# Dense stretches of a graph network, worked in groups of 512 nodes

## What was changed

Every dense stretch becomes one software pipeline over 13 groups of four windows (the last has one). In a slot each engine works on groups of different age: TensorE transposes four windows into one bank and multiplies them into another, ScalarE evicts with one instruction a group, VectorE adds the residual with an accumulated row sum, ScalarE squares (with the mean as bias, and an accumulated sum), takes the root and applies the scale. ScalarE's first copy of each window (`xb`) is gone, and so are the bias products with one row (L441). Tables and the output are stored by group. The bias of layer 0 is added inside the adjacency pass, `tmp`'s load from the second table and the small vectors are issued earlier, the batch norm's two sums are waited for in quarters, and work over 50 windows is now over 49. Buffers of one stage (`turned_rows`, `spent`) lie in tiles that are idle there.

```diff
+CB = 12
+NQ = -(-NB // 4)
...
+        def four(k):
+            return range(4 * k, min(4 * k + 4, NB))
+        def of(k):
+            return slice(4 * k, min(4 * k + 4, NB))
+        def slots(stages):
+            for n in range(NQ + max(lag for lag, _ in stages)):
+                for lag, f in stages:
+                    if 0 <= n - lag < NQ:
+                        f(n - lag)
+        def order(start, **lags):
+            at, count = {}, start
+            for n in range(NQ + max(lags.values())):
+                for name, lag in lags.items():
+                    if 0 <= n - lag < NQ:
+                        count += 1
+                        at[name, n - lag] = count
+            return at
+        turn_at = order(NQ, first=0, second=4)
+        prod_at = order(NQ, first=1, second=5)
+        mean_at = order(3 * NQ, first=1, second=4)
+        var_at = order(2 + 3 * NQ, first=2, second=5)
+        scale_at = order(3 * NQ, first=3, second=6)
+        def turned_rows(k, other=0):
+            if other:
+                return (zt, oht)[k % 2][:].rearrange("p a e -> p (a e)")
+            return oh[:, 2 * (k % 2):2 * (k % 2) + 2].rearrange("p a u e -> p (a u e)")
+        def turn_pe(t, k, bank):
+            for j, w in enumerate(four(k)):
+                last = nc.tensor.transpose(ps[:, bank, j * P:j * P + P], t[:, w, 0:D], ident[:])
+            return last
+        def product_pe(turned, k, bank, weights):
+            for j, w in enumerate(four(k)):
+                last = nc.tensor.matmul(ps[:, bank, j * D:j * D + D], turned[:, j * P:j * P + P], weights, start=True, stop=True)
+            return last
+        def turned_act(k, bank, turned):
+            n = len(four(k)) * P
+            return nc.scalar.activation(turned[:, 0:n], ps[:, bank, 0:n], ACT.Copy)
+        def squares_act(act, k, at, scratch):
+            act.wait_ge(s_mean, at)
+            for j, w in enumerate(four(k)):
+                n = (k % 2 * 4 + j) * D
+                last = nc.scalar.activation(scratch[:, n:n + D], x[:, w, :], ACT.Square, bias=st[:, 1, w:w + 1], accum_out=st[:, 2, w:w + 1])
+            last.then_inc(s_ssq, 1)
+        def root_act(act, k, at):
+            act.wait_ge(s_sq, at)
+            nc.scalar.activation(st[:, 3, of(k)], st[:, 2, of(k)], ACT.Sqrt).then_inc(s_sd, 1)
+        def norm_act(act, k, at):
+            act.wait_ge(s_scale, at)
+            for w in four(k):
+                last = nc.scalar.activation(x[:, w, :], x[:, w, :], ACT.Identity, bias=st[:, 1, w:w + 1], scale=st[:, 0, w:w + 1])
+            last.then_inc(s_norm, 1)
+        def wide_of(k, bank):
+            n = len(four(k)) * D
+            return ps[:, bank, 0:n].rearrange("p (w f) -> p w f", f=D)
+        def means_dve(k):
+            nc.vector.tensor_scalar(st[:, 1, of(k)], st[:, 0, of(k)], -1.0 / D, None, ALU.mult).then_inc(s_mean, 1)
+        def variance_dve(dve, k, at):
+            dve.wait_ge(s_ssq, at)
+            nc.vector.tensor_scalar(st[:, 2, of(k)], st[:, 2, of(k)], 1.0 / D, EPS, ALU.mult, ALU.add).then_inc(s_sq, 1)
+        def scales_dve(dve, k, at, link):
+            dve.wait_ge(s_sd, at)
+            link(nc.vector.reciprocal(st[:, 0, of(k)], st[:, 3, of(k)]))
+            nc.vector.tensor_tensor(st[:, 1, of(k)], st[:, 1, of(k)], st[:, 0, of(k)], ALU.mult).then_inc(s_scale, 1)
...
                     if layer == 1 and h == 0:
-                        sp.wait_ge(s_ready, at_stage["l1_rows"])
-                        sp.dma_start(ntab(tab1), tabx).then_inc(s_tab, 16)
+                        for k in range(NQ):
+                            sp.wait_ge(s_trow, k + 1)
+                            sp.dma_start(ntab(tab1)[:, of(k), :], tabx[:, of(k), :]).then_inc(s_tab, 16)
                     adjacency(layer, h)
...
-            sp.wait_ge(s_ready, at_stage["l2_left"])
-            sp.dma_start(ntab(tab2), left).then_inc(s_tab, 16)
+            for k in range(NQ):
+                sp.wait_ge(s_trow, NQ + k + 1)
+                sp.dma_start(ntab(tab2)[:, of(k), :], left[:, of(k), :]).then_inc(s_tab, 16)
...
+            sp.wait_ge(f_exp, NP)
+            sp.dma_start(tmp[:, 0:NB, :], ntab(tab2)[:, 0:NB, 0:D]).then_inc(s_tab, 16)
             sp.wait_ge(s_ready, at_stage["l2_sums_done"])
-            sp.dma_start(tmp, ntab(tab2)[:, :, 0:D]).then_inc(s_tab, 16)
-            for n, name in enumerate(("L2_gnn_conv_bias", "L2_gnn_bn_gamma")):
+            sp.dma_start(bc[:, 1, :], a["L3_gnn_b1"].partition_broadcast(P)).then_inc(s_vec, 16)
+            sp.wait_ge(s_ready, at_stage["l2_norm"])
+            for n, name in ((2, "L3_gnn_b2"), (3, "L3_gnn_gamma"), (4, "L3_gnn_beta")):
                 sp.dma_start(bc[:, n, :], a[name].partition_broadcast(P)).then_inc(s_vec, 16)
-            sp.wait_ge(s_ready, at_stage["l2_conv_bias_used"])
-            sp.dma_start(bc[:, 0, :], a["L2_gnn_bn_beta"].partition_broadcast(P)).then_inc(s_vec, 16)
+            for k in range(NQ):
+                sp.wait_ge(s_pe, prod_at["second", k])
+                sp.dma_start(ntab(tab3)[:, of(k), :], xr[:, of(k), :]).then_inc(s_tab, 16)
...
+            for k in range(NQ):
+                sp.wait_ge(s_norm, scale_at["second", k])
+                if k < NQ - 1:
+                    sp.dma_start(out[4 * k * P:4 * k * P + 4 * P, :].rearrange("(w p) f -> p w f", p=P), x[:, of(k), :]).then_inc(s_done, 16)
+                else:
+                    sp.dma_start(out[FULL * P:N, :], x[0:REST, FULL, :]).then_inc(s_done, 16)
+            sp.wait_ge(s_done, 16 * NQ)
...
+            def turned_hidden(k):
+                act.wait_ge(s_pt, turn_at["first", k])
+                if k >= 2:
+                    act.wait_ge(s_pm, prod_at["first", k - 2])
+                turned_act(k, k % 2, turned_rows(k)).then_inc(s_pa, 1)
+            def turned_table(k):
+                act.wait_ge(s_pt, turn_at["second", k])
+                if k >= 2:
+                    act.wait_ge(s_pm, prod_at["second", k - 2])
+                turned_act(k, 6 + k % 2, turned_rows(k, 1)).then_inc(s_pa, 1)
+            slots([(0, turned_hidden), (1, lambda k: squares_act(act, k, 2 * NQ + k + 1, spent)),
+                   (2, lambda k: root_act(act, k, 3 + 2 * NQ + k)), (3, lambda k: norm_act(act, k, 2 * NQ + k + 1)),
+                   (4, turned_table)])
...
+            slots([(0, turned_sums), (1, lambda k: squares_act(act, k, mean_at["first", k], spent)),
+                   (2, lambda k: root_act(act, k, var_at["first", k])), (3, lambda k: norm_act(act, k, scale_at["first", k])),
+                   (4, lambda k: squares_act(act, k, mean_at["second", k], spent2)),
+                   (5, lambda k: root_act(act, k, var_at["second", k])), (6, lambda k: norm_act(act, k, scale_at["second", k]))])
...
-            def spread(layer, weights):
-                pe.wait_ge(s_evict, 13 * (layer + 1))
-                for w in range(NB):
-                    if layer or w >= 2:
-                        pe.wait_ge(s_qe, NB * layer + w - 1)
-                    mm(ps[:, 5 + w % 2, 0:D], sumt[:, w * P:w * P + P], weights, start=True, stop=True).then_inc(s_qm, 1)
+            def spread(layer, weights, k):
+                if k == 0:
+                    pe.wait_ge(s_evict, 13 * (layer + 1))
+                if layer or k >= 2:
+                    pe.wait_ge(s_qe, NQ * layer + k - 1)
+                for j, w in enumerate(four(k)):
+                    last = mm(ps[:, 5 + k % 2, j * D:j * D + D], sumt[:, w * P:w * P + P], weights, start=True, stop=True)
+                last.then_inc(s_qm, 1)
...
             for n, t in enumerate((tmp, xr)):
-                pe.wait_ge(s_bng, n + 1)
                 for w in range(FULL + 1):
+                    if w % CB == 0 and w < 4 * CB:
+                        pe.wait_ge(s_bng, 4 * n + w // CB + 1)
                     k = P if w < FULL else REST
                     last = mm(ps[:, 4 + n, 0:D], ones[0:k, :], t[0:k, w, :], start=(w == 0), stop=(w == FULL))
                 last.then_inc(s_bn, 1)
-            project_pe(1, lint, D, 1, pe)
-            project_pe(2, w31, D, 2, pe)
+            pe.wait_ge(s_ready, at_stage["l2_norm"])
+            def turn_hidden(k):
+                if k >= 2:
+                    pe.wait_ge(s_pa, turn_at["first", k - 2])
+                turn_pe(tmp, k, k % 2).then_inc(s_pt, 1)
+            def product_hidden(k):
+                pe.wait_ge(s_pa, turn_at["first", k])
+                if k >= 2:
+                    pe.wait_ge(s_pe, prod_at["first", k - 2])
+                product_pe(turned_rows(k), k, 2 + k % 2, lint[:]).then_inc(s_pm, 1)
+            def turn_table(k):
+                pe.wait_ge(s_norm, 2 * NQ + k + 1)
+                if k >= 2:
+                    pe.wait_ge(s_pa, turn_at["second", k - 2])
+                turn_pe(x, k, 6 + k % 2).then_inc(s_pt, 1)
+            def product_table(k):
+                pe.wait_ge(s_pa, turn_at["second", k])
+                if k >= 2:
```

(213 more changed lines are left out.)

103 lines of the change are left out of this document (37 added, 66 removed).

## The program it belongs to

```python
def _layernorm(x):                       # per node, over 128 features, eps 1e-5
    return (x - mean(x)) * rsqrt(var(x) + 1e-5)

def reference(x, src, dst, ...):
    # L0: mean over the edges of x_clique[dst], then @ W.T + b
    # L1: (x @ W + b) summed over edges with deg_inv_sqrt[row] * deg_inv_sqrt[col], self loops too
    # L2: GATv2, 4 heads of 32: xl = x @ lin_l.T + b, xr = x @ lin_r.T + b, edge softmax by node,
    #     then + conv_bias, relu, batch norm over the nodes (mean and var over axis 0), @ lin_w.T + lin_b
    # L3: h = gelu([H[src], edge_attr] @ W1 + b1); agg = sum over edges of h @ W2 + b2
    #     layernorm(H + agg) * gamma + beta
    x = _layernorm(x + L0(x)); x = _layernorm(x + L1(x))
    x = _layernorm(x + L2(x)); x = _layernorm(x + L3(x))
    return x
```

## Baseline

| | |
|---|---|
| time, median of 3 (lowest to highest) | 8515.84 us (8512.48 to 8523.36) |
| profiled execution's own time; span | 8513.23 us; 8511.5 us |
| busy PE; DVE; ACT; POOL | 66%; 60%; 26%; 61% |
| stretch 1, after the adjacency pass of layer 0 | 2691.7 to 2793.6 us |
| adjacency pass of layer 1 | 2810.6 to 3334.0 us |
| stretch 2, after that of layer 1, up to the sum of both tables | 3334.0 to 3471.8 us |
| stretch 3, after the edge pass of layer 2, up to the end of the table's store | 5892.3 to 6206.1 us |
| stretch 4, after the edge pass of layer 3 | 8347.3 to 8511.5 us |

### One profiled run, no edit

The page is one execution under the profiler, slowest core; times in us unless marked ns, Lnnn a source line. Parts: engine busy times, 40 slices in busy tenths (PEclk is TensorE's granted clock), DMA queues, the critical chain, the costliest instruction groups (busy, mean ns, idle before and its releaser), DMA issues.

```text
span 8511.5 us, 116943 instructions
## 1 busy us (share of the span) xinstructions
PE 5612.2 (66%) x24996; PEld 3713.3 (44%) x24997; DVE 5077.1 (60%) x12216; ACT 2221.4 (26%) x9782; POOL 5185.9 (61%) x5046
## 2 busy tenths in 40 slices
PE   2566511117367798365565656655699999999993
PEld 2566500003134344255555545554455555555551
DVE  3688851117257887888888888885434343433436
ACT  0000000000000000166676766765222222222221
POOL 4777777778710700477777777770067777777771
PEclk6787855558688898566666666665555555555555
DMA  9511102115143653233333333342022222222232
GB/s 357 174 8 8 7 11 23 22 42 167 47 145 115 198 188 119 61 80 82 76 78 79 75 80 77 79 70 31 0 61 55 55 55 55 55 55 55 55 53 24
DMA packets 678658, 654.74 MB, mean 77 GB/s; under 512 B 530221, under 2 KB 564490, under 8 KB 670026
## 3 DMA queue, kind: packets, MB, share of 16 engines
q0 software_dynamic: 160640, 230.49, 13.1%
q1 hardware_dynamic: 357230, 302.83, 12.7%
q10 hardware_dynamic: 160348, 116.45, 4.3%
HBM read 522.45 MB, written 126.86 MB: 76 GB/s over the span
## 4 chain that ended last, share of the span: by engine, by line
PE 37%; POOL 22%; DVE 20%; issue 14%; DMA 3%; ACT 1%; DVEq 1%; ACTq 0%; POOLq 0%; SPq 0%
POOL atab L711 20%; PE ps L1152 9%; PE ps L1142 9%; PE ps L1022 9%; DVE oh L1560 3%; PE ps L1110 2%; DVE oht L1542 2%; DVE zt L1530 2%; PE ps L1133 2%; DVE big L1581 2%; DVE oh L1530 2%; PE ps L1066 2%; POOL g L760 1%; PE ps L439 1%; ACT msg L891 1%
## 5 line engine op out<-in xcount | busy, mean ns | idle before, releaser
L746 POOL DMA_INDIRECT big<-tab,big x1664 | 1685.2, 1013 | 1114.6 <-DMA big<-recd_dram 523.6
L760 POOL DMA_INDIRECT g<-tab,rec x1664 | 1570.1, 944 | 1006.0 <-issue 476.3
L711 POOL DMA_INDIRECT atab<-x x1568 | 1703.5, 1086 | 592.2 <-issue 496.1
L891 ACT ACTIVATE msg<-big,g 128x32 f32<-128x32 f32 x6656 | 1494.7, 308 | 266.8 <-PE ps L1110 253.5
L1110 PE MATMUL ps<-msg,oh 128*128 128x136 f32 x3328 | 878.4, 408 | 452.9 <-DVE big L1581 357.4
L1714 DVE TENSOR_TENSOR oht<-ps,g 128x256 f32<-128x256 f32 x832 | 353.1, 424 | 1208.8 <-PE ps L1142 476.7
L1152 PE MATMUL ps<-msg,oh 128*128 128x129 f32 x3328 | 1021.4, 462 | 33.8 <-DVE big L1399 33.3
L1152 PEld LDWEIGHTS ps<-msg,oh 128*128 128x128 f32 x3328 | 775.1, 323 | 575.9 <-ACT msg L921 274.4
L1142 PE MATMUL ps<-w31b,zt 16*128 16x256 f32 x1664 | 1012.6, 710 | 3.6 <-ACT zt L914 3.6
L1022 PE MATMUL ps<-big 128*128 128x512 bf16 (+1 forms) x3224 | 733.5, 380 | 419.9 <-DMA big<-atab 336.7
L1110 PEld LDWEIGHTS ps<-msg,oh 128*128 128x128 f32 x3328 | 680.4, 280 | 581.2 <-issue 317.2
(11 more groups left out here) (348 smaller groups left out, 7950.0 us busy)
## 6 DMA issues: line engine op xcount, KB each, us to landing
big<-atab SPq DMA_DIRECT2D x124, 800.0 KB, 4.8
atab<-big ACTq DMA_DIRECT2D x62, 1568.0 KB, 8.5
big<-atab SPq DMA_DIRECT2D x124, 768.0 KB, 4.6
xr<-drow SPq DMA_DIRECT2D x105, 512.0 KB
big<-tab,big POOLq DMA_INDIRECT x1664
g<-tab,rec POOLq DMA_INDIRECT x1664
atab<-x POOLq DMA_INDIRECT x1568, 2.2
xr<-lin_dram ACTq DMA_DIRECT2D x832, 8.0 KB
```

Source lines behind the costliest of these rows:

```text
L711: gp.indirect_dma_start(out=atab1, out_offset=bass.IndirectOffsetOnAxis(ap=idxall[:, t:t + 1], axis=0), in_=cntall[:, t:t + 1], in_offset= ...
L746: gp.indirect_dma_start(out=rows[:, s, u, :], out_offset=None, in_=tab2, in_offset=bass.IndirectOffsetOnAxis(ap=recb[:, y, 2 * j + u, 0:1] ...
L760: gp.indirect_dma_start(out=g[:, s, u, 0:D], out_offset=None, in_=table, in_offset=bass.IndirectOffsetOnAxis(ap=rec[:, k, 2 * (q % 2) + u, ...
L891: sc.activation(msg[:, s % 2, u, h * C:h * C + C], rows[:, s, u, h * C:h * C + C], ACT.Copy, scale=wback[:, y, 0, u, j * H + h:j * H + h + 1])
```

## Forecast, written ahead of the run

With one engine at a time in four dense stretches on the path, pipelining was to take them from 718 to 457 us, 261 less: 8255; plus 7 us unpriced, 8262 us, between 8220 and 8320.

## On the chip

The edit saved 4.2% of the run time.

| | before | after |
|---|---|---|
| time, median | 8517.64 us | 8155.19 us (8152.39 to 8162.09, 4 runs) |
| ratio after to before | | 0.9579, 95% interval 0.9567 to 0.9592 |
| span of the profiled execution | 8511.5 us | 8155.3 us |

What follows compares the result with a forecast made beforehand.

Steps and rivals of the forecast that it cites:

- One engine works at a time in the dense stretches: Four dense stretches, 718 us in all: one engine works at a time, and no edge pass starts before its table is stored.
- Stretch 1: Dense stretch after layer 0, 102 us before: ScalarE and VectorE some 3.5 us a group, 13 groups, 60 us with ends.
- Stretch 2: Dense stretch after layer 1, 138 us before: VectorE about 6 us a group, TensorE at half clock about 7; 98 us.
- The table's load and store hide, the batch norm saves 13 us more: Stretch 3, after layer 2: tmp's 13.5 us load goes ahead; quarters and work in waits save the batch norm another 13.
- Stretch 3's pipeline: Two projections and a layernorm after layer 2: 16 products and transposes, 7.2 us a group; 105 us instead of 207 with store.
- Stretch 4: Dense stretch after layer 3, 164 us before: ScalarE near 6.5 us a group, with draining and last store 111 us.
- The 7 us added for accumulated sums and handshakes: Allowance added to the whole time for ScalarE's accumulated row sums and short instructions' handshakes, which the rows do not price.
- TensorE gets half clock in the adjacency pass of layer 1: Strongest way to a slower kernel: that pass's 520 us would near double, time near 8770; slower was given 0.04.
- Function tables swapped in each group: Root, square and scale swap tables at 1.28 us a load, twice in 65 groups: up to 167 us, kernel near 8430.

## Review

### Why the prediction was right in direction and wrong in size

The main cause of the outcome is the overlap between groups. The change took the four dense stretches from 718 to 362 us, and with the same instructions in the same groups but one group at a time (every lag set to 0) they took 702 us and the kernel 0.9987 of the time before, against 0.9579. Groups, evictions of 512 columns, moved loads and stores by group together gained nearly nothing without it. In a group of the third stretch one step followed another for 12.9 us, while the busiest engine had 4.1 us of work in it; the pipeline turns the first number into the second. The overlap needed less work on VectorE as well: it had 434 us of work in the four stretches before, more than the 362 us they take now, and has 257 after, since sums are accumulated and ScalarE squares and scales. No run put the old layernorm back into the pipeline, so that share has no measured price.

The second cause is the bias products of one row in the two projections of the third stretch, which the change dropped. Put back into the changed kernel they cost 1.2%, 100 us; taken out of the kernel before they gained 1.1%, 93 us. The two causes do not add up in a simple way, since the run without overlap has no bias products either: at 8494 us it is 84 us slower than the kernel before without them (8410 us).

Point by point:

- *One engine works at a time in the dense stretches, and they all lie on the path.* Right: the stretches shortened by 356 us and so did the span of the profiled execution.
- *Stretch 1: ScalarE and VectorE some 3.5 us a group, 60 us.* The engine was right (ScalarE busy for 39.45 of 48 us); that is 3.2 us for each of 12.25 groups (49 windows in fours), where the sum had 3.5 and 13. Filling, draining and the last store were put at 14 us and came to some 9.
- *Stretch 2: VectorE 6 us and TensorE at half clock 7 us a group, 98 us.* Mis-sized: it took 71.9 us. TensorE ran at a granted clock of 0.86, not at half clock, and was no limit; VectorE with 66.17 of 72 us was, at 5.4 us a group.
- *The table's load and store hide, the batch norm saves 13 us more.* The load and the store did hide. The batch norm part took 88.5 us, 18 less than before, where the load and the 13 us make 26.5; the sum had carried 83 us for it, though its own terms leave 80. Seven whole passes of VectorE, 6.7 us each, and most of TensorE's two sums, 12.7 and 13.8 us, still follow one another. One of the pieces of work put into the waits, clearing a tile in 5.56 us, also ended 3.5 us after the first sum it was to hide behind.
- *Stretch 3's pipeline: 16 products and transposes, 7.2 us a group at half clock, 105 us.* This is the step that failed, and the largest miss, 46 us: it took 59.2. Two things in it were wrong. The clock of 0.50 was carried over from the old projections as if it belonged to the place in the kernel; it came with the one-row bias products, which the change removes. With them taken out of the kernel before the clock was 0.90 to 0.93; with them put back into the changed kernel it was 0.50 again, and the pipeline took 161 us. (The clock of 0.89 needed the overlap too: one group at a time and without bias products it was 0.53, with TensorE busy for 73.78 of 162 us.) And the mean of 0.47 us in the row of the transposes is the length of one pipelined record, not the share of the engine that a product or a transpose takes: at the lower clock four transposes took 1.11 us and four products 2.07, so that the group's 16 make 6.4 us, and at the higher 0.60 and 1.06. The limit was ScalarE at 4.12 us a group; TensorE needed about 3.5 (42.48 us over 12.25 groups).
- *Stretch 4: ScalarE 6.5 us a group, 111 us.* The engine was right and the group nearly so (6.8 us measured); the ends were put at 26 us and were 10. It took 94.2.
- *The 7 us added for accumulated sums and handshakes* were not needed: with its accumulator read a square of ScalarE came every 0.39 us, the read adding 0.1 us of that, and the handshakes hid behind the neighbouring groups.
- *TensorE gets half clock in the adjacency pass of layer 1.* Did not come: the pass took 523.4 us in both kernels. *Function tables swapped in each group.* Did not come: squares, copies, scalings and roots alternated, and the whole trace has six table loads.

So the forecast had the kind of gain right, and the limiting engine in stretches 1 and 4, and missed the size. All terms but the batch norm missed on the same side: 13 groups where 12.25 pass, generous ends, and in stretches 2 and 3 a TensorE at half clock.

The Trainium skill, page "ScalarE: Activation LUTs", section "What ACT_TABLE_LOAD costs", gives an ACTIVATE with immediate operands 186 ns and 0.833 ns an element, about 93 ns for each pointer operand, and an overlap of about 93 ns between neighbours. By it, as an estimate, the scale-and-shift of a window (128 elements, two pointer operands) is 0.48 us long and follows the one before after 0.39 us, so that four take 1.64 us. The trace agrees: 0.477 to 0.523 us long, 0.486 in the median, and four in 1.64 us.

### What to carry to other kernels

A chain of short steps that hop between engines, cut into groups, paid here only together with lags: count the steps of one group end to end (12.9 us here) and the busiest engine's share of it (4.1 us), and expect the second number times the groups plus a few slots. The work of the busiest engine is the floor, so move some of it to an engine with room (VectorE's 434 us would not have fitted into 362). Take an engine's share from how many instructions it gets through in a stretch, not from the mean length of one. Before a granted clock is carried into a forecast, look at which instructions run with it and how closely they follow one another, and whether the change alters either.

### What the runs showed of the hardware

A TensorE that the trace shows as busy without gaps can stay at half clock. In two projections of the kernel before and in the changed kernel with the bias products back, it was busy for 77.67 of 78, 74.39 of 76 and 160.39 of 161 us, at a granted clock of 0.50, 1.2 GHz; a product over one row stood beside each product over 128 rows. With 128 rows in its place (and other values) and the same count, the clock was 0.93 and 0.94, near the full level of 2.4 GHz, and the stretch took 37 us in place of 78. The Trainium skill, page "TensorE: Matmul & The Clock Gate", section "What's actually happening", says that the gate's ratio follows how busy the array has been. Read as busy time, that would have opened the gate in the 161 us; here it did not, so the busy share in a trace does not tell the clock.

One-row products are not the only companion of the low clock. Two more rows of the kernel before, one in the edge pass of layer 3, whose products with `w31b` span 16 rows, and the first projection of stretch 2, which has 128 rows in every product:

```profile
6300.00:6800.00 500.00, 496.63 (x1380) 284.84 (x1379) 199.82 (x788) 113.95 (x394) 371.20 (x394) 0.50 0.23 55
3334.00:3368.00 34.00, 31.83 (x99) 24.00 (x98) 17.51 (x51) 0.00 (x0) 0.00 (x0) 0.50 0.00 0
```

Both show a TensorE over 93% busy at 0.50. What sets the clock there was not tried; the edge pass of layer 3 is some 2,100 us long, so its clock is the larger open question in this kernel.

The low clock of a stretch with many gaps was seen as well: 0.54 in stretch 4, where TensorE worked 32.84 of 94 us. ScalarE, at 85.63 us, was the limit there.
